# One-core two-layer attention and expert kernel: all instructions in fixed orders, every attention tile turned by DMA, fc2 inside the attention, gates by tanh

### Which function is being tuned?

```python
# layer 0
xn = layernorm(x)
q, k, v = xn @ Wq.T, xn @ Wk.T, xn @ Wv.T
s = softmax(q @ k.T) * 128**-0.5 @ v              # 2 batches, 1024 x 1024 logits each
h = layernorm(xn) * gamma + beta
z = silu(h @ dequant(fc1) + b1) @ dequant(fc2) + b2   # 128 -> 512 -> 128
x = x + s * silu(xn + 0.5 * z)
# layer 1
xn = layernorm(x)
s = attention(xn)      # 16 heads of width 8, over the 2 rows that stand at one position
logits = xn @ router                               # 8 experts, top 2, softmax of the two
gate, up = xn @ gate_up[e] + bias                  # for all 8 experts
act = (clip(up, -7, 7) + 1) * min(gate, 7) * sigmoid(1.702 * min(gate, 7))
x = x + s * silu(sum_e w[e] * (act @ down[e] + down_bias[e]))
```

### Which lines change?

- The loops over attention tiles are gone: each engine has one written-out order for the whole kernel, and each TensorE call names the semaphore counts after which its PSUM bank is free.
- All 16 tiles are split as rows and turned by DMA: ScalarE casts the high part, GpSimd takes the low part of the first half, VectorE that of the second.
- fc1 of all chunks runs first; its outputs have four places (three of them in tiles that layer 1 uses later), and fc2 of the four chunks runs among the attention tiles, as do the columns, keys and values of chunks 2 and 3. The split of the expert weights on GpSimd waits for the last fc2.
- Layer 0's gate is `u * (1 + tanh(u/2))`, the factor 0.5 moved into the values, in place of a silu.
- The reciprocal square roots are a power of -0.5 on GpSimd in place of three Newton steps.
- Eight single PSUM banks (four pairs) take any use, by tables.
- The order of layer 1's calls is redrawn.

```diff
-        S = [ctx.enter_context(nc.psum_tensor(f"S{i}", [P, 2 * CHUNK], f32)) for i in range(2)]
-        TT = ctx.enter_context(nc.psum_tensor("TT", [P, 2 * CHUNK], f32))
...
+        PAIR = [ctx.enter_context(nc.psum_tensor(f"PAIR{i}", [P, 2 * CHUNK], f32)) for i in range(4)]
+        BANK = [PAIR[i // 2][:, i % 2 * CHUNK:(i % 2 + 1) * CHUNK] for i in range(8)]
...
+        hidden = ([yT[:, f, :] for f in range(FB)],
+                  thirds(x1T_hi[:, :], x1T_lo[:, :]),
+                  [halved[:, f * CHUNK:(f + 1) * CHUNK] for f in range(FB)],
+                  thirds(*(g[:, :, :, :].rearrange("p e h d -> p (e h d)") for g in (gup_hi, gup_lo))))
...
             def turn_by_dma(t, columns, rows, landed):
-                j, k = t % 2, t - BY_DMA + 1
-                sp.wait_ge(row_hi_ready, 2 * k)
+                j = t % 2
+                sp.wait_ge(row_hi_ready, 2 * (t + 1))
                 if landed is rows_lo_in:
-                    sp.wait_ge(row_lo_pool, k)
-                    sp.wait_ge(row_lo_dve, k)
-                sp.wait_ge(o_done, t - 1)
+                    lows_ready(sp, t)
+                if t >= 2:
+                    sp.wait_ge(o_done, t - 1)
...
+            def roots(c, which):
+                r = slice(c * CT, (c + 1) * CT)
+                pool.wait_ge(variances_ready, c + 1)
+                g.tensor_tensor(rs[:, which, r], rs_arg[:, which, r], minus_half[:, which, r], ALU.pow)\
+                    .then_inc(roots_ready, 1)
...
+            def expert_high(e):
+                pool.wait_ge(l1_in, 16 * 4)
+                pool.wait_ge(fc2_done, CHUNKS)
+                g.tensor_copy(gup_hi[:, e, :, :], gup_sb[:, e, :, :]).then_inc(gup_ready, 1)
...
+            def row_lo(t, h):
+                j = t % 2
+                r = slice(h * CHUNK, (h + 1) * CHUNK)
+                pool.wait_ge(row_hi_ready, 2 * t + h + 1)
+                if t >= 2:
+                    pool.wait_ge(rows_lo_in[j], turned_rows(t - 2))
+                g.tensor_tensor(prow_lo[j][:, r], probs[:, j, r], prow_hi[j][:, r],
+                                ALU.subtract).then_inc(row_lo_pool, 1)
...
+            def half_tanh(c):
+                act.wait_ge(u_ready, c + 1)
+                a.activation(FC2_BANK[c], u0[:, :], ACT.Tanh, scale=0.5).then_inc(gtanh_ready, 1)
...
+            def twice_silu(c):
+                dve.wait_ge(gtanh_ready, c + 1)
+                v.scalar_tensor_tensor(gate0[:, ds(c * CT, CT), :], tiles_of(FC2_BANK[c]), 1.0,
+                                       tiles_of(u0[:, :]), ALU.add, ALU.mult).then_inc(gate0_ready, 1)
...
-            def turn(t, j):
-                pe.wait_ge(exp_done, t + 1)
-                for h in range(2):
-                    if not isinstance(t, int) or t >= 1:
-                        pe.wait_ge(pt_lo_ready, 2 * t - 1 + h)
-                    for k in range(CT):
-                        at = h * CHUNK + k * P
-                        ins = nc.tensor.transpose(T[h][:, k * P:(k + 1) * P], probs[:, j, at:at + P],
-                                                  ident[:, :])
-                    ins.then_inc(pt_done, 1)
...
+            fc1(3, 3, (y_ready, 12))
+            fc2(0, (y_ready, 13))
+            fc2(1, (y_ready, 14))
+            logit(2, (exp_done, 1))
+            logit(3, (exp_done, 2))
+            weighted(0, (y_ready, 15))
+            x_columns(2, (y_ready, 16))
+            x_columns(3, (exp_done, 3))
+            weighted(1, (exp_done, 3))
+            logit(4, (gate0_ready, 1), (o_read, 1))
+            logit(5, (exp_done, 4))
+            fc2(2, (o_read, 2))
+            weighted(2, (exp_done, 5))
+            weighted(3, (exp_done, 5))
+            values(2, (xt_lo_ready, 3))
+            logit(6, (exp_done, 6))
+            k_columns(2, (xt_lo_ready, 4))
+            values(3, (gate0_ready, 2))
+            logit(7, (o_read, 4))
+            k_columns(3, (gate0_ready, 3))
+            weighted(4, (v_lo_ready, 3))
...
```

More of the change, by code:

```diff
@@ L224, in build, with thirds @@
[L224 to L230, removed]
+        def thirds(*parts):
+            return [p.bitcast(f32)[:, f * CHUNK:(f + 1) * CHUNK] for p in parts for f in range(2)]
@@ L277, in build, with lows_ready, after @@
         block = ctx.enter_context(nc.Block())
         def turned_rows(t):
-            return 16 * ((t - BY_DMA) // 2 + 1)
+            return 16 * (t // 2 + 1)
+        def lows_ready(engine, t):
+            if LOWS_BY_POOL[t]:
+                engine.wait_ge(row_lo_pool, sum(LOWS_BY_POOL[:t + 1]))
+            if LOWS_BY_POOL[t] < 2:
+                engine.wait_ge(row_lo_dve, 2 * (t + 1) - sum(LOWS_BY_POOL[:t + 1]))
+        def after(engine, free):
+            for s, n in free:
+                engine.wait_ge(s, n)
@@ new lines, in _ @@
+            roots(3, slice(0, 2))
+            h_lo(1)
+            h_lo(2)
+            fc2_integers()
+            h_lo(3)
+            fc2_scales()
+            constants()
+            half_bias()
+            layer1_small()
+            layer1_high()
+            layer1_low()
+            layer1_negated(wneg_hi, w1_hi, 2)
+            layer1_negated(wneg_lo, w1_lo, 3)
+            row_lo(0, 0)
+            row_lo(1, 0)
+            residual_of_ffn(0)
+            residual_of_ffn(1)
+            residual_of_ffn(2)
@@ L567, in _ @@
+            residual_of_ffn(3)
+            residual(0)
+            row_lo(2, 0)
+            row_lo(3, 0)
+            residual(1)
+            row_lo(4, 0)
+            row_lo(5, 0)
+            residual(2)
+            residual(3)
+            row_lo(6, 0)
+            residual(4)
+            root(0)
+            row_lo(7, 0)
+            residual(5)
             norm(0)
             norm(1)
+            row_lo(8, 0)
+            row_lo(9, 0)
+            residual(6)
+            residual(7)
@@ L580, in _ @@
+            expert_low(1)
+            expert_high(2)
+            row_lo(13, 0)
+            expert_low(2)
+            expert_high(3)
+            residual(10)
+            residual(11)
+            row_lo(14, 0)
+            expert_low(3)
+            expert_high(4)
+            row_lo(15, 0)
+            root(2)
+            residual(12)
             norm(8)
+            residual(13)
             norm(9)
-            residual(13, 1)
-            residual(14, 0)
-            residual(15, 1)
@@ L585, in _ @@
-            split(0, 0)
-            newton(2, 0)
+            residual(14)
+            expert_low(4)
+            expert_high(5)
+            residual(15)
+            expert_low(5)
+            expert_high(6)
+            expert_low(6)
+            expert_high(7)
+            expert_low(7)
             weigh(0)
-            newton(2, 1)
+            root(3)
+            norm(12)
+            norm(13)
             weigh(1)
             weigh(2)
-            newton(2, 2)
             weigh(3)
-            context(0, 0)
+            split(0, 0)
@@ new lines, in _ @@
+            h_columns(1)
+            values_hi(0)
+            k_hi(0)
+            values_hi(1)
+            k_hi(1)
+            hidden_rows(0, 0)
+            hidden_rows(0, 1)
+            h_columns(2)
+            hidden_rows(0, 2)
+            second_norm(3)
+            hidden_rows(0, 3)
+            hidden_rows(1, 0)
+            h_columns(3)
+            hidden_rows(1, 1)
+            hidden_rows(1, 2)
+            hidden_rows(1, 3)
+            hidden_rows(2, 0)
+            hidden_rows(2, 1)
@@ new lines, in _ @@
+            hidden_rows(2, 2)
+            hidden_rows(2, 3)
+            hidden_rows(3, 0)
+            hidden_rows(3, 1)
+            hidden_rows(3, 2)
+            hidden_rows(3, 3)
+            exp_table()
+            exp(0)
+            exp(1)
+            row_hi(0, 0)
+            row_hi(0, 1)
+            row_hi(1, 0)
+            row_hi(1, 1)
+            half_tanh(0)
+            exp(2)
+            exp(3)
+            row_hi(2, 0)
+            row_hi(2, 1)
+            row_hi(3, 0)
+            row_hi(3, 1)
@@ new lines, in _ @@
+            half_tanh(1)
+            x_hi(2)
+            x_hi(3)
+            exp(4)
+            exp(5)
+            row_hi(4, 0)
+            row_hi(4, 1)
+            row_hi(5, 0)
+            row_hi(5, 1)
+            half_tanh(2)
+            values_hi(2)
+            k_hi(2)
+            values_hi(3)
+            exp(6)
+            row_hi(6, 0)
+            k_hi(3)
+            row_hi(6, 1)
+            exp(7)
+            row_hi(7, 0)
+            row_hi(7, 1)
+            norm(2)
+            norm(3)
@@ L826, in _ @@
+            exp(8)
+            exp(9)
+            row_hi(8, 0)
+            row_hi(8, 1)
+            row_hi(9, 0)
+            row_hi(9, 1)
+            exp(10)
+            exp(11)
+            row_hi(10, 0)
+            row_hi(10, 1)
+            norm(6)
+            norm(7)
             row_hi(11, 0)
             row_hi(11, 1)
-            late_exp(12)
+            exp(12)
+            half_tanh(3)
+            exp(13)
```

(335 more changed lines are left out.)

1272 lines of the change are left out of this document (522 added, 750 removed).

### What did one profiled run look like?

One profiled execution on the slowest core, in us unless ns is written; L12 is line 12 of the kernel. 1 busy time (PEld: TensorE's weight loads), 2 busy tenths in 40 slices (PEclk: granted clock), 3 DMA queues, 4 the chain that ended last, 5 costly groups with the idle time before them and its releaser, 6 DMA issues.

```text
span 212.4 us, 4013 instructions
## 1 busy us (share of the span) xinstructions
PE 188.5 (89%) x1258; PEld 114.7 (54%) x1258; DVE 168.1 (79%) x406; ACT 142.3 (67%) x250; POOL 112.9 (53%) x170
## 2 busy tenths in 40 slices
PE   1086599999999999999697899999999999999982
PEld 0052587694978787865646544455444443544440
DVE  0989999333588788899788978989998989699834
ACT  0556219749667575768799679488975894896640
POOL 1066040449264444238978249867339939395940
PEclk9999889999999999999999999999999999999996
DMA  6890000000000000006676235323231404543521
GB/s 171 265 356 4 0 3 0 0 5 0 0 0 5 0 0 5 0 3 132 115 77 133 39 113 174 118 98 101 101 94 57 146 7 136 148 118 107 160 77 49
DMA packets 20946, 16.57 MB, mean 78 GB/s; under 512 B 11544, under 2 KB 15904, under 8 KB 20800
## 3 DMA queue, kind: packets, MB, share of 16 engines
q1 hardware_dynamic: 20352, 15.61, 26.8%
q10 hardware_dynamic: 576, 0.73, 1.3%
HBM read 12.60 MB, written 1.11 MB: 65 GB/s over the span
## 4 chain that ended last, share of the span: by engine, by line
PE 75%; DVE 12%; DMA 6%; issue 2%; ACT 2%; POOL 2%; DVEq 0%; ACTq 0%; SPq 0%; POOLq 0%
PE TT L1699 10%; PE S L1498 7%; PE S L1500 7%; PE S L1499 7%; PE O L1583 6%; PE S L1549 6%; PE TT L1571 4%; DMA pT_lo<-q_sb 4%; PE S L1699 3%; DMA x_sb<-x 2%; PE TT L1505 2%; PE X L1549 2%; PE TT L1704 1%; PE O L1500 1%; PE O L1499 1%
## 5 line engine op out<-in xcount | busy, mean ns | idle before, releaser
L535 POOL TENSOR_TENSOR hT<-s_sb,x_sb 128x512 f32<-128x512 f32 x15 | 19.1, 1275 | 13.0 <-PE TT L1699 11.9
L535 POOL TENSOR_TENSOR hT<-yT,gate 128x512 f32<-128x512 f32 x16 | 20.3, 1273 | 6.9 <-PE S L1699 5.5
L1699 PE MATMUL TT<-hT,down_sb 128*128 128x512 f32 x46 | 23.3, 598 | 0.0
L714 ACT CAST pT_hi<-TT 128x512 f16<-128x512 f32 x22 | 11.8, 589 | 13.7 <-PE TT L1571 12.4
L1117 DVE TENSOR_REDUCE neg_max<-S 128x1024 f32 (+1 forms) x11 | 13.5, 1224 | 7.7 <-PE S L1500 7.6
L486 POOL TENSOR_TENSOR hz<-sg,x_sb 128x128 f32 (+1 forms) x16 | 7.3, 457 | 19.3 <-DVE sg L1140 19.2
L434 POOL TENSOR_TENSOR hT_lo<-hT,hT_hi 128x512 f16<-128x512 f32 x4 | 4.6, 1158 | 21.4 <-DVE hT_hi L1057 21.4
L1583 PE MATMUL O<-v_lo,pT_hi 128*128 128x128 f16 x88 | 15.3, 219 | 0.0
L1583 PE MATMUL O<-v_hi,pT_hi 128*128 128x128 f16 x88 | 15.3, 219 | 0.0
L1583 PE MATMUL O<-v_hi,pT_lo 128*128 128x128 f16 x88 | 15.3, 219 | 0.0
L1129 DVE TENSOR_TENSOR pT_lo<-TT,pT_hi 128x512 f16<-128x512 f32 x22 | 14.1, 679 | 0.3 <-ACT pT_hi L714 0.3
(11 more groups left out here) (337 smaller groups left out, 621.1 us busy)
## 6 DMA issues: line engine op xcount, KB each, us to landing
gate<-halved_dram SPq DMA_DIRECT2D x16, 256.0 KB, 3.1
x_sb<-halved_dram SPq DMA_DIRECT2D x16, 256.0 KB, 3.3
x_sb<-x SPq DMA_DIRECT2D x4, 256.0 KB, 6.2
gup_sb<-gup SPq DMA_DIRECT2D x1, 1024.0 KB
out<-hz SPq DMA_DIRECT2D x3, 256.0 KB, 3.1
down_sb<-down SPq DMA_DIRECT2D x1, 512.0 KB
w_sb<-w1s SPq DMA_DIRECT2D x1, 260.0 KB
q_sb<-q ACTq DMA_DIRECT2D x1, 256.0 KB, 5.3
```

The costliest lines, as they stand in the source:

```text
L535: g.tensor_tensor(actw[:, n % 2, :], act32[n % 4], wb_slots[n % SLOTS], ALU.mult).then_inc(actw_ready, 1)
L714: a.copy(pT_hi[:, j, h * CHUNK:(h + 1) * CHUNK], T[h]).then_inc(pt_hi_ready, 1)
L1699: mm(SUM_BANK[c], down_sb[:, e, :], actw[:, n % 2, :], start=(e == 0), stop=(e == EXPERTS - 1)).then_inc(down_done, 1)
```

### What were the times without the change?

| what | value |
|---|---|
| time, median of 3 runs | 213.45 us (213.16 to 213.54) |
| span of the profiled execution | 212.4 us |
| TensorE matmul busy | 188.5 us (89%) |
| VectorE busy | 168.1 us (79%) |
| ScalarE busy | 142.3 us (67%) |
| GpSimd busy | 112.9 us (53%) |
| DMA moved | 16.57 MB in 20946 packets |

### What was predicted before the run?

TensorE, busy without a gap from 58.5 to 94.5 us, was taken to bound the attention; 213.45 - 9.6 (turns) - 4 (start) - 1 (before layer 1) + 1.5 (transfer waits) = 200.4 us, 8 chances in 10 for 194 to 208 us.

### Faster or slower?

New time over old: 0.9543, so faster.

The changed kernel takes 203.71 us (203.12 to 204.71), the kernel before 213.5 us in the same runs: ratio 0.9543, 95% interval 0.9498 to 0.9587, so 9.8 us less. The forecast was 200.4 us with 194 to 208. Fast executions are compared with fast ones: of the run with the Newton chains put back, one slow execution of four is left out, which makes its median 210.66 in place of 211.33 us. The profiled execution of the kernel before took 214.29 us, 0.8 us above its median, and that of the changed kernel 203.63 us, so what is read from the two profiles adds up to 10.5 us and not to 9.8.

What follows compares the result with a forecast made beforehand.

Steps and rivals of the forecast that it cites:

- Turns taken off TensorE: Attention, eleven tiles: eight TensorE transposes each, 0.87 us in the chain of waits, leave a stretch without waits; 9.6 us saved.
- Room on the other engines: Attention stretch of 36 us: the other engines have room, VectorE busy 31.0 us, ScalarE 23.8 and GpSimd 14.7.
- The start: First 25 us: Newton chains become GpSimd powers, saving 2 us of TensorE idle before 10.6 us and 2 us after.
- Waits in the attention: First attention tiles: 22 DMA transposes, landing 3.2 us after issue, at worst 5.0, with two buffers, cost 1.5 us.
- The strongest rival: Attention: transfers at 5.3 us per tile cost 20 us more, half filled by fc2; 219.5 us. Any slowdown over 0.2%: 0.11.
- between attention and layer 1: 94.5 to 121 us: fc2, half the columns and the values move into the attention; 1 us of 4.3 us idle saved.
- layer 1 and end: Layer 1: order redrawn with the same multiplies, so nothing was taken.

### Why the prediction came out as it did

**The main cause.** The time fell by 9.8 us, from 213.5 to 203.7 us, mainly because TensorE no longer turns the probabilities of eleven attention tiles. By the profiles TensorE's busy time fell by 10.4 us and its idle time by 0.1 us. With as many turns put back into the changed kernel as pure TensorE work, whose result nothing reads, it took 6.2 us longer: that is the part of the 9.8 us which a run shows for them. The powers in place of the Newton chains are the second part: alone in the kernel before they saved 2.1 us. With chains put back into the changed kernel it took 7.0 us longer, but there chunk 1's chain also waited for chunk 2, and the order around it was laid out for the powers, so this is likely more than the chains' own price. As 6.2 and 7.0 us come to more than the whole gain, the parts do not simply add up.

**Turns taken off TensorE: forecast -9.6 us, right in mechanism.** The forecast took 0.87 us for each of eleven tiles, from a stretch in which TensorE never waited. Busy time bears the work out: the transposes put back make TensorE 8.9 us busier. Of this 2.5 us fall into waits that the changed kernel has and the kernel before had not, so the turns are worth 6.2 us of time.

**Room on the other engines: the reason was too weak.** The forecast said that VectorE, busy 31.0 of the 36 us there, had room. With three quarters of the transposes of ten tiles taken out of the kernel before and everything else kept, TensorE's busy time fell by 5.2 us and the kernel gained 3.7 us; VectorE was then busy 31.5 of 32.8 us, and the chain of waits ran along it. The forecast's own numbers say the same: 36.0 us less the turns of ten tiles, 8.7 us, leaves 27.3 us, less than VectorE's 31.0 us of work there. The change also splits the low parts between GpSimd and VectorE, which the forecast did not count; VectorE is busy 44.5 of the 55.7 us of the changed attention. That this split is what made the room is likely, but no run took it back alone.

**The start: forecast -4 us, mis-sized.** The forecast took 2 us from the first 10.6 us and 2 us from there to 25 us. Measured, TensorE idles 1.1 us less in the first (8.7 in place of 9.8, as it works 1.88 us there) and 2.0 us less in the second (2.8 in place of 4.85), but it stands another 0.8 us up to 36.3 us, where the kernel before stood 0.1 us up to the end of its chunk work. So 2.4 us are kept. The mechanism held: with the powers alone the kernel before was 2.1 us faster. The forecast counted each shortened chain as a gain on the path; the first gave 1.1 of 2 us.

**Waits in the attention: forecast +1.5 us, measured +3.0 us, and the cause named was only a part.** The forecast charged them to the latency of the transfers. In the changed kernel 2.4 of the 3.0 us do end with a transfer that lands. But without 14 of the 32 transfers the kernel took 204.7 us, no less than with them, and TensorE idled 2.9 us in the attention, then in part for results of VectorE. With VectorE's 14 low halves gone it took 203.9 us and TensorE idled 2.8 us. Neither alone sets these waits, and both at once were not tried. The chain of waits runs through row maxima, exponentials, casts, the issue of transfers and their landing in turn, so a long chain behind a fixed order is likely, but only argued; no run shortened it as a whole.

**The strongest rival: the transfers set the pace, 219.5 us. It did not happen.** The 5.3 us per tile that it took from the last five tiles of the kernel before held layer-1 work and the waits of that passage. The transfers land in 3.3 us in the median with 32 of them, 3.2 with ten, and removing 14 of the 16 low ones saved nothing.

**Sum.** By the profiled pair: TensorE's work -10.4 (forecast -9.6), start -2.4 (-4), attention waits +3.0 (+1.5), between attention and layer 1 -1.2 (-1), layer 1 and end +0.5 (0). That is -10.5 against -13.1. The two wrong sizes, start and waits, are 3.1 us of error, of which the other terms take back 0.5. The time came out 3.3 us above the forecast of 200.4 us and not 2.6, because the profiled execution of the kernel before was 0.8 us slower than its median. The work term holds more than the turns. The kernel before ran TensorE at half clock from about 24.6 to 28.0 us, where half of the time is extra:

```profile
24.00:25.00 1.00, 0.81 (x6) 0.81 (x7) 1.00 (x3) 0.44 (x1) 0.00 (x0) 0.78 0.00 0
25.00:28.00 3.00, 3.00 (x16) 3.00 (x16) 2.93 (x13) 0.78 (x1) 1.66 (x2) 0.50 0.00 0
28.00:29.00 1.00, 1.00 (x11) 1.00 (x11) 0.96 (x3) 0.00 (x0) 0.72 (x1) 1.00 0.00 0
```

The third number from the end is the granted clock (0.50 is 1.2 GHz, 1.00 is 2.4). At 0.50 for about 3.4 us, some 1.7 us of busy time are lost, by estimate; the changed kernel shows 1.00 throughout its start. Without them the busy time fell by 8.7 us, close to the 8.9 us that the transposes put back cost. So it is partly luck that the fall in busy time, 10.4 us, comes near the forecast of 9.6.

What the deferral of fc2, the free choice of banks, the tanh gate and the new order of layer 1 are worth by themselves was not tried.

### What carries over to other kernels?

When one engine's busy time and the span fall by the same amount, check its idle time by stage before crediting one cause: here a shorter start (-2.4 us) and new waits (+3.0 us) cancelled behind an unchanged total. Before crediting work taken off the bounding engine, look at the next one: with VectorE's load as it was, 31 of 36 us, 5.2 us less work on TensorE gave 3.7 us of time. A transfer that ends last in a list of waits need not set them alone: taking 14 transfers away saved nothing, as other waits came in their place. When a part is put back to price it, put it back as it was: chains grouped in another way cost 7.0 us here, where the part alone had saved 2.1 us in the kernel before.

### What did the hardware show that was not expected?

A subtraction by VectorE of two tiles in SBUF takes up to 2.4 times its usual time when GpSimd works beside it. The low halves of the changed kernel by GpSimd and by VectorE (ns min/median/max), and the old ones of the kernel before, where one input came from PSUM:

```profile
L552 POOL TENSOR_TENSOR qk_lo<-probs,qk_hi x16: 1156/1162/1667, 40.6 to 98.3; 128x512 f16<-128x512 f32 x16
L1195 DVE TENSOR_TENSOR qk_lo<-probs,qk_hi x16: 679/692/1647, 41.1 to 102.2; 128x512 f16<-128x512 f32 x16
```

```profile
L1129 DVE TENSOR_TENSOR pT_lo<-TT,pT_hi x22: 671/678/692, 58.6 to 93.9; 128x512 f16<-128x512 f32 x22
```

Where both engines subtract at once, VectorE's pair takes 2.81 us and GpSimd's 2.73 (timeline of the changed kernel: start us, us, line):

```profile
40.64 2.73 POOL L552 TENSOR_TENSOR qk_lo<-probs,qk_hi 128x512 f16<-128x512 f32 x2 [1.31 <-ACT qk_hi L789]
41.11 2.81 DVE L1195 TENSOR_TENSOR qk_lo<-probs,qk_hi 128x512 f16<-128x512 f32 x2 [0.86 <-ACT qk_hi L789]
```

The Trainium skill, page "SBUF — State Buffer", section "Who interferes with whom", says that a VectorE instruction with two inputs in SBUF contends with a GpSimd instruction that reads SBUF. The trace agrees: in the pair shown a subtraction by VectorE takes 1.4 us, against 0.69 us in the median of all 16, and one by GpSimd 1.37 us, against 1.16. With an input in PSUM, VectorE's took 0.69 us at most.

A power on GpSimd costs by its size: 1.0 us for 4 elements per partition, 1.67 for 8 (1.67 to 2.02 in the changed kernel) and 2.93 for 16. In the kernel before with the powers alone (ns min/median/max):

```profile
L431 POOL TENSOR_TENSOR rs<-rs_arg,minus_half x4: 1013/1357/2926, 7.1 to 25.8; 128x4 f32<-128x4 f32 x2, 128x8 f32<-128x8 f32 x1, 128x16 f32<-128x16 f32 x1
```

TensorE's clock did not follow the length of the wait alone. It fell to 1.2 GHz after a wait of 3.4 us in the kernel before and after one of 2.3 us in the same kernel with the powers, both times followed by a turn and a second wait of 0.4 us; in the changed kernel with the chains put back it stood at 2.4 GHz after a wait of 3.8 us.
